# Input reads reordered, a second buffer for expert weights, and another order of the final rows

**Profile.** How to read it: one execution, slowest core, us unless ns; L and a number is a source line. 1 busy time by engine, 2 the same in 40 slices (tenths; PEclk the granted TensorE clock), 3 DMA queues, 4 the chain that set the end, 5 groups by cost and what they waited for, 6 DMA issues and landing times.

```text
span 418.5 us, 5764 instructions
## 1 busy us (share of the span) xinstructions
PE 359.4 (86%) x1699; PEld 246.1 (59%) x1699; DVE 235.4 (56%) x867; ACT 149.3 (36%) x358; POOL 171.9 (41%) x259
## 2 busy tenths in 40 slices
PE   8899999999998992115999999999999998997670
PEld 6788886566776661002646657484857665473450
DVE  0665567476788998887866574613130403945140
ACT  2333332246576895431023030412213130964100
POOL 0220035000458898000531353618345355576762
PEclk9999999899999997555969999999999999999695
DMA  7944634600033455920120272606543469968220
GB/s 237 357 141 143 207 120 134 226 13 2 20 108 127 154 188 188 36 3 2 38 67 10 66 136 83 123 11 147 124 102 61 100 129 360 327 208 276 101 88 25
DMA packets 50399, 52.16 MB, mean 125 GB/s; under 512 B 12305, under 2 KB 43202, under 8 KB 50370
## 3 DMA queue, kind: packets, MB, share of 16 engines
q1 hardware_dynamic: 44418, 40.67, 33.1%
q0 software_dynamic: 5952, 11.15, 12.1%
HBM read 33.84 MB, written 17.96 MB: 124 GB/s over the span
## 4 chain that ended last, share of the span: by engine, by line
PE 57%; DVE 12%; POOL 11%; DMA 7%; issue 6%; SPq 3%; ACT 1%; POOLq 0%; DVEq 0%; ACTq 0%
PE ps L850 13%; PE ps L813 11%; PE ps L640 7%; PE ps L616 5%; PE ps L632 5%; PE ps L713 3%; PE ps L785 3%; DVE qexp L1089 2%; DMA wdn_s<-wdn 2%; POOL rstd L1495 2%; DVE heads L1279 2%; PE ps L726 2%; PE ps L856 2%; PE ps L753 2%; DMA ysum<-yb,idx 2%
## 5 line engine op out<-in xcount | busy, mean ns | idle before, releaser
L850 PE MATMUL ps<-wdn_s,ht_all 128*128 128x256 f32 x320 | 75.3, 392 | 3.7 <-DMA wdn_s<-wdn 3.7
L813 PE MATMUL ps<-xgt,wup_s 128*128 128x512 f32 x160 | 73.6, 613 | 4.6 <-ACT ht_all L1426 2.8
L850 PEld LDWEIGHTS ps<-wdn_s,ht_all 128*128 128x128 f32 x320 | 61.5, 196 | 14.1 <-DMA wdn_s<-wdn 4.2
L1537 POOL DMA_INDIRECT xg<-table,idx x32 | 32.2, 1008 | 82.1 <-DVE idx L1216 47.8
L1426 ACT ACTIVATE ht_all<-ps,bup_s 128x512 f32<-128x512 f32 x40 | 27.3, 684 | 89.4 <-PE ps L813 89.4
L813 PEld LDWEIGHTS ps<-xgt,wup_s 128*128 128x128 f32 x160 | 29.9, 195 | 42.2 <-issue 37.0
L1544 POOL DMA_INDIRECT ysum<-yb,idx x20 | 34.4, 1718 | 29.2 <-DVE yb L1248 24.6
L616 PE MATMUL ps<-wqkv_s,heads 128*128 128x264 f32 x128 | 33.2, 407 | 2.1 <-DMA heads<-xt 2.0
L726 PE MATMUL ps<-wp_s,turned 128*128 128x264 f32 x128 | 33.7, 385 | 0.0
L640 PE MATMUL ps<-ht_all,wqkv_s 128*128 128x512 f32 x64 | 31.8, 621 | 0.0
L1248 DVE TENSOR_SCALAR yb<-ps,gate 128x256 f32<-128x256 f32 x20 | 8.8, 480 | 38.8 <-PE ps L856 38.8
(11 more groups left out here) (197 smaller groups left out, 609.8 us busy)
## 6 DMA issues: line engine op xcount, KB each, us to landing
wdn_s<-wdn SPq DMA_DIRECT2D x8, 640.0 KB
h_all<-x SPq DMA_DIRECT2D x8, 512.0 KB, 5.7
ht_all<-xtq SPq DMA_DIRECT2D x8, 512.0 KB, 3.6
table<-x SPq DMA_DIRECT2D x32, 128.0 KB, 1.7
ysum<-x SPq DMA_DIRECT2D x32, 128.0 KB, 1.8
h_all<-ysum SPq DMA_DIRECT2D x8, 512.0 KB, 9.7
out<-h_all SPq DMA_DIRECT2D x8, 512.0 KB, 4.2
heads<-xt SPq DMA_DIRECT2D x7, 512.0 KB, 4.2
```

The lines of the kernel that those rows point to most:

```text
L813: mm = pe.matmul(ps[:, f % 2, :], wup_s[:, c, f * P:(f + 1) * P], xgt[:, c, :], start=(c == 0), stop=(c == C - 1))
L850: pe.matmul(ps[:, down_bank(e, j), 0:D], mid[:, f, j * P:(j + 1) * P], wdn_s[:, f, :], start=(f == 0), stop=False)
L1537: pool.indirect_dma_start(out=xg[:, e % 2, j, :], out_offset=None, in_=table[:, :], in_offset=bass.IndirectOffsetOnAxis(ap=idx[:, e, j:j + ...
```

**Timings so far.**

| | before |
|---|---|
| time, median of 3 runs (lowest to highest) | 420.19 us (419.29 to 420.72) |
| the profiled execution's own time | 420.44 us |
| its span in the trace | 418.5 us |
| TensorE busy (matmul) | 359.4 us, 86% |
| VectorE / ScalarE / GpSimd busy | 235.4 / 149.3 / 171.9 us |
| the chain that ended last, by engine | PE 57%, DVE 12%, POOL 11%, DMA 7%, issue 6% |
| DMA in the stretch 353 to 380 us | share 0.82, 269 GB/s |
| DMA in the stretch 4.4 to 24 us | share 0.92, 308 GB/s |
| Sync's issue of the third block's transposed input | starts at 13.40 us |
| the last indirect DMA issue | starts at 410.36 us, takes 0.97 us |
| one read of up weights / of down weights | 682.0 KB / 640.0 KB and two of 43.0 KB |

**Reference program.**

```python
def attn(H):                                     # 16 heads of 16
    q, k, v = split(H @ W_qkv.T + b_qkv)
    q, k = elu(q) + 1, elu(k) + 1
    kv, k1 = einsum('bhnd,bhnv->bhdv', k, v), k.sum(axis=2)
    out = (q @ kv) / clip(sum(q * k1), 1e-6)
    out = out @ W_proj.T + b_proj
    return layernorm(out) * gamma + beta + H     # residual
def ffn(x):                                      # E = 8, GS = 2, F = 682
    Sm = softmax(x @ Wr + br)
    G, idx = top_k(Sm.T, 512)                    # tokens of each expert
    mid = silu(x[idx] @ W_up[expert // 2] + b_up[expert // 2])
    out = mid @ W_down[expert] + b_down[expert]
    return zeros.at[idx].add(G * out)
x = layernorm(x + attn(x))
x = layernorm(x + ffn(x))
```

**Change tried.** Four edits. The opening reads: blocks 0 and 1 go out first, then block 2 and block 3 each as soon as the key steps that free their buffers are done, with the constants and weights behind them; the loop begins at the fifth block. The weights: a second up buffer and a second down buffer are laid in a part of `ht_all` that is dead by then, experts alternate, and each read is issued a stage sooner. The bulk reads of `ysum`: all eight are issued together, with no weight read between them, and the last down weights are read before the stores. The final rows: VectorE takes the moments of block 0 ahead of the fifth expert's sums, ScalarE puts the four normalised rows of the fifth expert between expert 7's activations, and GpSimd does one factor step before the fifth expert's output scatters. In the last part of the diff, unchanged in effect, `into` takes the index j as an argument.

```diff
         dead = ht_all[:].rearrange("p c n -> p (c n)")
         mid = dead[:, 0:FT * KSEL].rearrange("p (f k) -> p f k", f=FT)
         hot = dead[:, FT * KSEL:FT * KSEL + NT * P // 2].bitcast(BF16).rearrange("p (k s) -> p k s", s=NT)
+        wdn_b, wup_b = (dead[:, FT * KSEL + NT * P // 2 + at:FT * KSEL + NT * P // 2 + at + width]
+                        for at, width in ((0, FT * D), (FT * D, C * F)))
+        wdn_b = wdn_b.rearrange("p (f d) -> p f d", f=FT)
+        wup_b = wup_b.rearrange("p (c f) -> p c f", c=C)
         iotas = sb("iotas", [P, P, NT], BF16)
         spare = sb("spare", [P, 1])
         eq4 = sb("eq4", [P, NT, KT])
 ...
         wdn_s = sb("wdn_s", [P, FT, D])
+        wups, wdns = (wup_s, wup_b), (wdn_s, wdn_b)
 ...
             sp.dma_start(ht_ring[:, 0, :, HALVES:BLK], xt_t[:, :, HALVES:BLK]).then_inc(s_ring[0], 16)
+
+            sp.dma_start(ht_ring[:, 1], xt_t[:, :, BLK:2 * BLK]).then_inc(s_ring[1], 16)
             sp.dma_start(h_all[:, 0:TB, 0:D], x_t[:, 0:TB, :]).then_inc(s_h[0], 16)
-            load_block(0, 1)
+            sp.dma_start(h_all[:, TB:2 * TB, 0:D], x_t[:, TB:2 * TB, :]).then_inc(s_h[1], 16)
             sp.dma_start(rw[:, R_BK + D:R_ALL], rows[:, R_BK + D:R_ALL]).then_inc(s_rows, 16)
+
+            sp.wait_ge(s_kmm, 2)
+            sp.wait_ge(s_h[0], 16)
+            load_block(1, 0)
             sp.dma_start(cs[:], cst).then_inc(s_wts, 16)
             sp.dma_start(stp[:], steps).then_inc(s_wts, 16)
+            sp.dma_start(col_s[:], cols).then_inc(s_cols, 16)
+            sp.dma_start(wr_s[:], wr.rearrange("(c p) e -> p c e", p=P)).then_inc(s_wts, 16)
+            sp.dma_start(bq_s[:], bq).then_inc(s_wts, 16)
+            sp.dma_start(bv_s[:], bv).then_inc(s_wts, 16)
+            sp.dma_start(bup_s[:], bup).then_inc(s_wts, 16)
+
+            sp.wait_ge(s_kmm, 4)
+            sp.wait_ge(s_h[1], 16)
+            load_block(1, 1)
             for at in (0, W_V):
                 sp.dma_start(wqkv_s[:, :, at:at + D],
                              wqkv.rearrange("(c p) e -> p c e", p=P)[:, :, at:at + D]).then_inc(s_wts, 16)
             sp.dma_start(wp_s[:, :, 0:D], wp.rearrange("(c p) e -> p c e", p=P)).then_inc(s_wts, 16)
             sp.dma_start(wpn_s[:], wpn.rearrange("(c p) e -> p c e", p=P)).then_inc(s_cols, 16)
-            sp.dma_start(col_s[:], cols).then_inc(s_cols, 16)
-            sp.dma_start(wr_s[:], wr.rearrange("(c p) e -> p c e", p=P)).then_inc(s_wts, 16)
-            sp.dma_start(bq_s[:], bq).then_inc(s_wts, 16)
-            sp.dma_start(bv_s[:], bv).then_inc(s_wts, 16)
-            sp.dma_start(bup_s[:], bup).then_inc(s_wts, 16)
+
 ...
-            with sp.Fori(1, NB // 2) as i:
+            with sp.Fori(2, NB // 2) as i:
 ...
             def load_up(g):
-                sp.dma_start(wup_s[:], wup[g].rearrange("(c p) f -> p c f", p=P)).then_inc(s_wup, 16)
+                if g:
+                    sp.wait_ge(s_wup, 16 * g)
+                sp.dma_start(wups[g % 2][:], wup[g].rearrange("(c p) f -> p c f", p=P)).then_inc(s_wup, 16)
 
             def load_down(e):
                 full = (FT - 1) * P
-                sp.dma_start(wdn_s[:, 0:FT - 1, :],
+                to = wdns[e % 2]
+                if e:
+                    sp.wait_ge(s_wdn, 48 * e)
+                sp.dma_start(to[:, 0:FT - 1, :],
                              wdn[e, 0:full, :].rearrange("(f p) d -> p f d", p=P)).then_inc(s_wdn, 16)
                 for side in range(2):
-                    sp.dma_start(wdn_s[side * SIDE:side * SIDE + FR + 1, FT - 1, :], wdn[e, full:F + 1, :]).then_inc(s_wdn, 16)
+                    sp.dma_start(to[side * SIDE:side * SIDE + FR + 1, FT - 1, :], wdn[e, full:F + 1, :]).then_inc(s_wdn, 16)
 
 ...
+            sp.wait_ge(s_qmm, C * NB)
+            load_up(1)
+            load_down(1)
+            for e in range(2, LATE + 2):
+                sp.wait_ge(s_dmm, KT * (e - 1))
+                load_down(e)
+                if e % GS == 0 and e // GS + 1 < G:
                     sp.wait_ge(s_umm, FT * e)
-                    load_up(e // GS)
-                sp.wait_ge(s_dmm, KT * e)
-                load_down(e)
+                    load_up(e // GS + 1)
 
 ...
             sp.wait_ge(s_ybfree, LATE + 2)
-            for b in range(NB // 2):
+            for b in range(NB):
                 load_rows(b)
-            sp.wait_ge(s_umm, FT * (LATE + 1))
-            load_up((LATE + 1) // GS)
-            for b in range(NB // 2, NB):
-                load_rows(b)
-            sp.wait_ge(s_dmm, KT * (LATE + 1))
-            load_down(LATE + 1)
+            sp.wait_ge(s_dmm, KT * (E - 2))
+            load_down(E - 1)
             for b in range(NB - 2):
                 sp.wait_ge(s_fin, TB * (b + 1))
                 store_block(b)
             for b in range(NB - 2, NB):
                 sp.wait_ge(s_fin_last, TB * (b - NB + 3))
                 store_block(b)
-            sp.wait_ge(s_dmm, KT * (E - 1))
-            load_down(E - 1)
             sp.wait_ge(s_late, 16 * LATES * KT)
 
         @block.tensor
 ...
             dve.wait_ge(s_add, 16 * KT * LATE)
+            block_moments(0)
             dve.wait_ge(s_ylate, 16 * KT)
             for j in range(KT):
                 late_sum(LATE, j, yb)
-                block_moments(j)
-            for b in range(KT, NB):
+                if j == 1:
+                    block_moments(1)
+            for b in range(2, NB):
                 block_moments(b)
 ...
-            for j in range(KT):
-                normed(NT + j, o_late[0][:, j, :], yb[:, j, :])
             for f in range(FT):
                 up(E - 1, f)
+                if f < KT:
+                    normed(NT + f, o_late[0][:, f, :], yb[:, f, :])
 
 ...
-            into(LATE, yb)
+            for j in range(KT):
+                into(LATE, j, yb)
             factors(4 * TB, 2 * TB)
             pool.wait_ge(s_into, 16 * KT)
             late_rows(1)
             factors(6 * TB, 2 * TB, False)
             factors(NT, KT)
 
-            into(LATE + 1, y_sixth)
+            for j in range(KT):
+                into(LATE + 1, j, y_sixth)
+            factors(NT + KT, KT, False)
             pool.wait_ge(s_out, 16 * NB)
             for j in range(KT):
                 late_out(LATE, j, s_fin)
-            factors(NT + KT, KT, False)
             pool.wait_ge(s_into, 2 * 16 * KT)
             late_rows(2)
```

More of the change, by code:

```diff
@@ L562, in _ @@
                     sp.dma_start(table_t[:, :, D + EH * h:D + EH * (h + 1)], prob[:, h]).then_inc(s_probout, 16)
-            for e in range(1, LATE + 1):
-                if e % GS == 0:
+            sp.wait_ge(s_qmm, C * NB)
[5 more added lines that the diff above has]
+                if e % GS == 0 and e // GS + 1 < G:
                     sp.wait_ge(s_umm, FT * e)
-                    load_up(e // GS)
-                sp.wait_ge(s_dmm, KT * e)
-                load_down(e)
+                    load_up(e // GS + 1)
             def load_rows(b):
@@ L812, in expert @@
                         if f < FT - 1:
-                            mm = pe.matmul(ps[:, f % 2, :], wup_s[:, c, f * P:(f + 1) * P], xgt[:, c, :],
+                            mm = pe.matmul(ps[:, f % 2, :], wups[e // GS % 2][:, c, f * P:(f + 1) * P], xgt[:, c, :],
                                            start=(c == 0), stop=(c == C - 1))
@@ L818, in expert @@
                                 mm = pe.matmul(ps[at:at + FR, f % 2, 0:HALVES].rearrange("p (a k) -> p a k", a=2),
-                                               wup_s[:, c, f * P:F],
+                                               wups[e // GS % 2][:, c, f * P:F],
                                                xgt[:, c, :].rearrange("p (a b k) -> p b a k", a=2, b=2)[:, side],
@@ L849, in expert @@
                                 pe.wait_ge(s_mid, e * FT + (f + 3))
-                            pe.matmul(ps[:, down_bank(e, j), 0:D], mid[:, f, j * P:(j + 1) * P], wdn_s[:, f, :],
+                            pe.matmul(ps[:, down_bank(e, j), 0:D], mid[:, f, j * P:(j + 1) * P], wdns[e % 2][:, f, :],
                                       start=(f == 0), stop=False)
@@ L855, in expert @@
                         at = slice(side * SIDE, side * SIDE + FR + 1)
-                        pe.matmul(ps[:, down_bank(e, 2 * pair + side), 0:D], mid[at, FT - 1, pair * P:(pair + 1) * P], wdn_s[at, FT - 1, :],
+                        pe.matmul(ps[:, down_bank(e, 2 * pair + side), 0:D], mid[at, FT - 1, pair * P:(pair + 1) * P], wdns[e % 2][at, FT - 1, :],
                                   start=False, stop=True, tile_position=(side * SIDE, 0)).then_inc(s_dmm, 1)
@@ L1570, in late_rows, with into @@
                                             in_offset=bass.IndirectOffsetOnAxis(ap=idx[:, LATE + k, j:j + 1], axis=0)).then_inc(s_ylate, 16)
[L1573 to L1578, removed]
+            def into(e, j, y):
+                pool.wait_ge(s_y, KT * e + (j + 3))
```

(2 more changed lines are left out.)

**Estimate beforehand.** GpSimd's queue of indirect DMAs was taken to set the end, TensorE the key phase. Opening 1.5, scatters 2.5 and earlier TensorE 1.0 sum to 5.0 us off 420.19: 415.2 us, range 411.5 to 417.8.

**Outcome.** The kernel now needs 1.2% less time.

The changed kernel takes 414.96 us, the median of 4 runs (413.1 to 415.69); the kernel before, timed beside it, 419.74 us (418.94 to 420.72). The ratio is 0.9878 with a 95% interval of 0.9838 to 0.9919, so 1.2% less time, clear of the noise. The profiled execution took 415.69 us, its span 413.9 us against 418.5 us.

The account below looks back on a forecast made before the run.

Parts of the forecast that it names:

- GpSimd scatters the fifth sum when the last bulk read has landed: Near the end: the fifth sum's scatter, at 363.86 us, was taken to start when the last bulk read has landed.
- 0.68 MB of weights in the bulk reads: Bulk reads near the end: without these up weights, at 269 GB/s, both scatters come 2.5 us sooner.
- Over 10 us of TensorE time go, but little of it sets the end: Experts 6 and 7: TensorE's losses go, over 10 us, but shorter waits for late results give perhaps 1 us.
- The opening gap of 1.48 us should close, I count it all: Key phase: reading the third block about 3 us sooner closes TensorE's gap before 19.13 us, worth 1.5 us.
- The gather of partial sums could be held back by eight reads in one queue: Before the fifth scatter: gather landing another 6 us later would give about 423.5 us; chance of slower 0.04.

**Why the time came out as predicted, and why one step was wrong.**

The prediction was 415.2 us (411.5 to 417.8), the measured time 414.96 us against 419.74. The main cause of the faster time that the traces show is in the last stretch, from the first bulk read of `ysum` to GpSimd's last indirect DMA, which fell from 69.28 to 66.81 us. Of those 2.5 us, 1.9 come from VectorE's order: it takes the moments of block 0 while it waits for the gather, and so hands GpSimd the factors that stand ahead of the fifth expert's scatter one block sooner. From VectorE's first sum to that scatter the four traces with the old order have 11.97 to 11.98 us, three of the four with the new one 10.04 or 10.05, and one block's moments take 1.93 us of VectorE. Timed, putting only that order back in the changed kernel cost 0.6% (ratio to the kernel before 0.9939 in place of 0.9878, the intervals just overlapping). That the total came within 0.3 us of the prediction is luck: the prediction had 5.0 us in three terms, and the traces show 0.5 us of opening and 2.5 us of last stretch.

**"GpSimd scatters the fifth sum when the last bulk read has landed": wrong.** This is the step that failed (the scatter is the indirect DMA that writes expert 5's sums back to `ysum`), and with it the term of 2.5 us for 0.68 MB of weights taken out of those reads. With the second buffers and earlier weight reads alone the kernel took 418.14 us against 419.26 us (ratio 0.9994, 0.9963 to 1.0026), and the scatter started 22.82 us after the first bulk read, as before (22.78), although the last bulk read then landed 18.1 us after the first was issued, in place of 19.9. With VectorE's order alone put back in the changed kernel, the time from first sum to scatter went back from 10.05 to 11.97 us. What really held it can be read in the trace of the kernel before. GpSimd's timeline there, with VectorE's last step for block 3:

```profile
361.04 0.17 DVE L1284 TENSOR_SCALAR heads<-heads 128x4 f32<-128x4 f32 x1
...
361.35 1.01 POOL L1560 TENSOR_TENSOR heads<-heads,cs 128x4 f32<-128x4 f32 x1 [0.95 <-DVE heads L1284]
362.53 0.20 POOL L1564 TENSOR_TENSOR heads<-heads 128x4 f32<-128x4 f32 x1 [0.17 <-POOL heads L1560]
363.86 1.04 POOL L1577 DMA_INDIRECT ysum<-yb,idx  x1 [1.14 <-issue]
```

GpSimd waited 0.95 us for VectorE, did the factors, and issued the scatter after a fixed 1.14 us. I took that 1.14 for a wait on the reads; "issue" means that nothing in the profile held it, and the same 1.14 stands in the changed kernel. In GpSimd's program its eight waits for the bulk reads stand in that time, and all of them had been met. The true gate was two rows higher, the wait for VectorE; the chain of waits that I had read goes there through VectorE's moments (L1279), too, and not through a bulk read. The last bulk read, in the view of its line, had been issued at 349.6 us and landed 11.4 us later, at 361.0 us, 2.9 us before the scatter:

```profile
L573 SPq DMA_DIRECT2D h_all<-ysum x1: 3377/3377/3377, 349.6 to 349.6; - x1
...
DMA to landing us min/median/max: 11.4/11.4/11.4
```

**"0.68 MB of weights in the bulk reads": a second gate close behind the first.** The scatter has two gates, GpSimd's factors and the landing of all bulk reads. In the kernel before the reads have landed at 361.0 us, 1.7 us before the factors are done (362.73 us). The new order takes 1.9 us off the factors, more than those 1.7, so in the kernel before with only the new order the scatter meets the second gate: the last read lands 0.3 us after the factors, and sum to scatter is 10.37 us in place of 10.05. Then the scatters themselves land late, and 17.38 us from this scatter to that of expert 6 turn into 18.62. Net, the order alone gained nothing clear of the noise in time (418.39 us, ratio 1.0002, 0.9971 to 1.0033), and 1.1 us of last stretch in the trace. Order and weights together, with the old opening, gave 0.4% (ratio 0.9960, 0.9925 to 0.9995) and 66.87 us in the last stretch, 2.4 us less than before. So in the traces the weight reads matter mainly by letting the new order keep its gain. That my 2.5 us for the scatters matched the 2.1 us (22.78 to 20.68) that the traces show is chance: right sum, wrong gate. Why the scatters landed late with the order alone is not shown. The DMA engines moved 361 GB/s in the 4 us from the first of them, against 235 in the kernel before and at most 266 in the others; the up weights had landed at 352.7 us, 8 us before, and whether the reads pushed back behind them or the output stores were in the way no run separates.

**"Over 10 us of TensorE time go, but little of it sets the end": right.** TensorE's last matmuls ended 52.7 us after the first bulk read where it had been 64.1. When the changed kernel read the last down weights late again, TensorE lost 8.8 us of that, and the time stayed at 415.15 us (ratio 0.9896, 0.9863 to 0.9928), with 28.42 us from the scatter of expert 6's sums to GpSimd's last issue against 28.40. I had given TensorE 1.0 us of effect; it is 0.7, from 29.12 us in that stretch to the 28.4 us that every kernel with either the weights or the order has. In the kernel before TensorE was on the path at the very end: VectorE's last sums waited for it, and GpSimd for VectorE.

```profile
405.26 0.88 DVE L1295 SCALAR_TENSOR_TENSOR heads<-ps,gate,heads 128x256 f32<-128x256 f32 x2 [1.28 <-PE ps L856]
...
407.56 0.72 POOL L1560 TENSOR_TENSOR heads<-heads,cs 128x2 f32<-128x2 f32 x1 [0.82 <-DVE heads L1284]
```

Neither wait stands in the changed kernel. With the late down read TensorE ended 0.04 us before VectorE came to its result, so about 9 us of TensorE were free there and hardly more.

**"The opening gap of 1.48 us should close, I count it all": the gap closed, the term was too large.** The read of the third block goes out at 11.22 us in place of 13.40, 2.2 us sooner and not 3, which was enough. The key phase ends 0.45 us sooner in the first pair of traces, 0.7 us in the means of four traces with the new opening and four with the old. The constants now come later, and with them a cast of GpSimd, which meets a two-input operation of VectorE on which TensorE waits. The two rows, from the kernel after:

```profile
26.73 3.59 POOL L1532 CAST iotas<-cs 128x4096 bf16<-128x4096 f32 x1
...
27.90 2.97 DVE L943 SCALAR_TENSOR_TENSOR heads<-heads 128x512 f32<-128x512 f32 x1
...
31.02 2.00 PE L650 MATMUL ps<-h_all,heads 128*128 x8 [0.45 <-DVE heads L943]
```

VectorE's operation takes 0.68 us elsewhere and 2.97 us here; it ends 0.55 us after the cast. In the kernel before the cast ran from 19.74 to 23.33 us, and the same operation, begun at 22.26, ended at 23.88, 0.55 us after it too, but with only 1.62 us in all and no wait of TensorE for it. The Trainium skill, page "SBUF — State Buffer", section "SBUF: two separate sides", says that VectorE, in an operation with two SBUF inputs, and GpSimd hold their shared port pair exclusively for a whole instruction, so that the loser blocks; both pairs of rows here agree with that, as each VectorE operation began while the cast ran and ended 0.55 us after it, a little less than the 0.68 us that it needs by itself. The new gap was 0.78 us in the kernel with the opening alone.

**"The gather of partial sums could be held back by eight reads in one queue": did not happen.** From the first bulk read to the first sum it was 10.80 us before, 10.63 after, and 10.85 with the weights alone.

**What stays open.** The traced terms are about 0.5 us of opening and 2.5 us of last stretch, 0.7% of the time. The timed ratio gives 1.2% (0.8 to 1.6%), and its variant with the late down read 1.0% (0.7 to 1.4%), so some 2 us are not accounted for. They may go with the opening: the change without it gave 0.4% (0.05 to 0.75%), an interval that does not meet the one of the change. But the opening alone gave only 0.3% (0.03 to 0.55%), no two traces differ by more than 1.3 us at the last key group (56.87 to 58.18 us), and from there to the first bulk read no trace with the new opening was shorter than the shortest with the old (281.12 against 280.73 us). The 1.7 us that the first pair of traces has besides lie in a stretch of lower clock that one execution of the kernel before had; whether the new opening makes such stretches rarer these runs can't say. By the timed ratios, then, the opening may weigh as much as VectorE's order (0.8% lost without the one, 0.6% without the other), and only the order's part is traced to its cause. Nor was it tried to take GpSimd's 28.4 us apart.

**What to carry to other kernels.**

Where an engine's instruction starts a fixed time after its own last one, "issue" is no wait: go back to the wait in front of that run of instructions, ask what stands ahead in program order, and look when each transfer that is under suspicion landed. Two gates close together (1.7 us here) hide part of what either change is worth: in the traces the last stretch gained 0.7 and 1.1 us with either alone and 2.4 us with both, and timed neither alone could be told from nothing (0.9994 and 1.0002). And when reads are reordered, look at which engine's work moves with the data, as a cast of 3.6 us moved here into the way of another engine.

**What the runs showed of the hardware.**

TensorE's granted clock can fall in the middle of dense work: in one execution of the kernel before it was 0.65 on average from 74 to 78 us (between the levels of 1.2 and 2.4 GHz), with TensorE busy for all of the four microseconds and for the four before; a query group took 3.57 us instead of 1.96. The other seven executions had 1.00 there. In the changed kernel with VectorE's order put back the mean was 0.96 over 212 to 330 us, against 0.99 after, again with TensorE busy throughout (118.00 of 118.00 us). Single traces of this program differ by up to 4 us between the last key group and the first bulk read (280.73 to 284.80 us), the three longest being those with the lower clock, which is more than most parts of the change are worth.

GpSimd's indirect DMAs that gather or scatter 128 rows took about 0.96 us of its queue each and 0.30 us between two, in the kernel before at a DMA share of 0.82 (353 to 380 us) as at 0.23 (392 to 406 us). Twenty of them stand between the scatter of expert 6's sums and the last issue, and with the gaps between them they make up about 25 of those 28.4 us.
